# Multiplying some one-hot pairs twice: a graph network with sparse passes and attention

### What is the reference?

```python
def _gcn_conv(h, W, b, src, dst, norm):      # called three times
    h = h @ W
    msg = h[src] * norm[:, None]
    out = jax.ops.segment_sum(msg, dst, num_segments=N)
    return out + b
...
# attention
e = jax.nn.leaky_relu(eh[src] + ee + et[dst], negative_slope=NEG_SLOPE)
e_max = jax.ops.segment_max(e, dst, num_segments=N)
...
ex = jnp.exp(e - e_max[dst])
denom = jax.ops.segment_sum(ex, dst, num_segments=N)
a = ex / denom[dst]
msg = ft[src] * a[:, :, None]
rst = jax.ops.segment_sum(msg, dst, num_segments=N)
```

### What was edited?

In the sparse passes each pair's matmul is issued two times into the same bank, each time with `start=True`, so that the second writes the same product again; the semaphore is raised by the second. In attention the same is done for the odd pairs only. No wait, buffer or other instruction differs.

```diff
@@ gcn
         LAG = 4
+        TIMES = 2
@@ aggregate
-                            mm = pe.matmul(ps[cycle[s]][:, 0:F + 1], hot[:, 2 * half + h, b, :], rows[:, slot, :], start=True, stop=True)
+                            for _ in range(TIMES):
+                                mm = pe.matmul(ps[cycle[s]][:, 0:F + 1], hot[:, 2 * half + h, b, :], rows[:, slot, :], start=True, stop=True)
                             if b % 2:
                                 mm.then_inc(aggregated.h, 1)
@@ sum_pairs
-                            mm = pe.matmul(ps[4 + b % 4][:, 0:HCOLS], hot[:, u, b, :], rows[:, q % RGROUPS, b, :], start=True, stop=True)
+                            for _ in range(1 + b % 2):
+                                mm = pe.matmul(ps[4 + b % 4][:, 0:HCOLS], hot[:, u, b, :], rows[:, q % RGROUPS, b, :], start=True, stop=True)
                             if b % 2:
                                 mm.then_inc(summed.h, 1)
```

### What does the profiler show before the change?

The page is one execution under the profiler, slowest core; times in us unless marked ns, Lnnn a source line. Parts: engine busy times, 40 slices in busy tenths (PEclk is TensorE's granted clock), DMA queues, the critical chain, the costliest instruction groups (busy, mean ns, idle before and its releaser), DMA issues. The chain is left out here.

```text
span 5832.5 us, 82423 instructions
## 1 busy us (share of the span) xinstructions
PE 4472.2 (77%) x21018; PEld 3251.0 (56%) x21019; DVE 2851.9 (49%) x7377; ACT 2013.3 (35%) x5278; POOL 3458.9 (59%) x3588
## 2 busy tenths in 40 slices
PE   3777777767777777777777749999967777777898
PEld 2555555544445444544444549999945555555566
DVE  5344444434433433333333533333358888888645
ACT  3444444433433333343333324444431111111221
POOL 2777777777777776777777352222227777777001
PEclk7888888877877776787778559999978888888899
DMA  7555555566666664555444552222245555555101
GB/s 211 137 140 139 139 140 139 132 200 188 193 195 188 188 195 125 163 156 142 138 138 138 144 174 36 36 35 36 36 152 170 166 168 166 163 163 150 57 1 44
DMA packets 484768, 790.56 MB, mean 136 GB/s; under 512 B 208029, under 2 KB 337814, under 8 KB 477622
## 3 DMA queue, kind: packets, MB, share of 16 engines
q0 software_dynamic: 179904, 468.85, 31.4%
q1 hardware_dynamic: 304502, 317.59, 17.0%
HBM read 591.79 MB, written 194.31 MB: 135 GB/s over the span
## 5 line engine op out<-in xcount | busy, mean ns | idle before, releaser
L981 POOL DMA_INDIRECT rows<-node_rows,psrc x2496 | 2362.4, 946 | 813.1 <-issue 574.3
L1247 PE MATMUL ps<-rows,hot 128*128 128x257 f32 x4992 | 1843.6, 496 | 731.5 <-DMA rows<-node_rows,psrc 579.6
L1062 DVE TENSOR_TENSOR shared<-shared,ps 128x257 f32 x2496 | 1055.5, 423 | 1781.5 <-PE ps L1247 1455.1
L1247 PEld LDWEIGHTS ps<-rows,hot 128*128 128x128 f32 x4992 | 1048.0, 239 | 1401.0 <-DMA rows<-node_rows,psrc 1070.0
L2186 POOL DMA_INDIRECT rows<-attn_table,psrc x832 | 795.4, 956 | 342.4 <-issue 234.9
L1179 ACT ACTIVATE hot<-iota_f,pdl 128x128 f32<-128x128 f32 x2496 | 758.6, 388 | 54.4 <-PE ps L1247 54.1
L2479 PE MATMUL ps<-rows,hot 128*128 128x264 f32 x1664 | 547.4, 476 | 195.9 <-DVE rows L2287 139.3
L1819 POOL DMA_INDIRECT resid<-feat,slot_node x105 | 165.1, 1572 | 622.1 <-DVE feat L1834 619.1
L2479 PEld LDWEIGHTS ps<-rows,hot 128*128 128x128 f32 x1664 | 350.8, 227 | 314.1 <-DVE rows L2287 149.8
L2308 DVE TENSOR_TENSOR sums<-sums,ps 128x264 f32 x832 | 356.6, 429 | 85.8 <-PE ps L2479 22.8
L1936 PEld LDWEIGHTS ps<-feat 128*128 128x128 f32 x3360 | 393.6, 193 | 8.4 <-DVE feat L1863 2.4
(11 more groups left out here) (458 smaller groups left out, 4669.4 us busy)
## 6 DMA issues: line engine op xcount, KB each, us to landing
slot_rows<-blank SPq DMA_DIRECT2D x112, 520.0 KB, 4.7
hot_table<-hot SPq DMA_DIRECT2D x104, 512.0 KB, 4.0
hot<-hot_table SPq DMA_DIRECT2D x52, 1024.0 KB, 5.4
rows<-node_rows,psrc POOLq DMA_INDIRECT x2496, 2.8
feat<-in_edge_attr_dram SPq DMA_DIRECT2D x832, 32.0 KB
feat<-slot_rows SPq DMA_DIRECT2D x105, 130.0 KB
rows<-attn_table,psrc POOLq DMA_INDIRECT x832
node_rows<-shared SPq DMA_DIRECT2D x99, 128.5 KB, 4.3
```

Of the source, the lines that this page charges most:

```text
L981: g.indirect_dma_start(rows[:, n % RING, :], None, tables[k % 2], bass.IndirectOffsetOnAxis(ap=psrc[:, n:n + 1], axis=0)).then_inc(row_sem ...
L1062: v.tensor_tensor(row, row, ps[banks(k, i)[h * G + b]][:, 0:F + 1], ALU.add).then_inc(added.h, 1)
L1247: mm = pe.matmul(ps[cycle[s]][:, 0:F + 1], hot[:, 2 * half + h, b, :], rows[:, slot, :], start=True, stop=True)
```

### What were the times without the change?

| what | value |
|---|---|
| profiled execution | 5834.31 us, span 5832.5 us |
| PE (TensorE matmul) | 4472.2 us busy, 77% of the span, 21018 instructions |
| PEld (weight load) | 3251.0 us, 56% |
| DVE (VectorE) | 2851.9 us, 49% |
| ACT (ScalarE) | 2013.3 us, 35% |
| POOL (GpSimd) | 3458.9 us, 59% |

### What happened to the run time?

Change in run time: +0.65%.

The changed kernel takes 5870.25 us (median of 8 runs, 5866.93 to 5875.5) beside 5833.77 us for the kernel before: a ratio of 1.0065, 95% interval 1.0054 to 1.0076, or 36 us more. The profiled execution has a span of 5865.0 us against 5832.5.

What follows compares the result with a forecast made beforehand. It took GpSimd's gathers to bound the sparse passes (no change) and VectorE as attention's near limit. Attention's 52 x 0.3 = 16 us gain, less a few us of burst ends, gave 12 us less: 5820 us, range 5796 to 5868.

Steps and rivals of the forecast that it cites:

- the sparse passes are paced by GpSimd and stay as they are: Sparse passes: gathers set the pace at 19.95 us for sixteen pairs, so nothing gained or lost, within some 5 us.
- the forecast of 18 to 19 us: Sparse passes: TensorE's sixteen doubled pairs need 15 to 16 us, plus 2.6 to 3.5 us other work, under 19.95.
- the extra work holds TensorE's clock up: Sparse passes: added work fills waits for gathered rows and should hold the clock at 1.0; attention's gain assumes it stays up.
- a held clock makes sums return sooner and shortens a group by 0.3 us, 16 us in all: Attention: a group of sixteen pairs falls from 20.4 to near 20.1 us, 52 x 0.3 = 16 us, of at most 22.
- the extra products hide behind VectorE's messages: Attention: eight extra multiplications cost 3.8 us a group, mostly during VectorE's messages; only 0.2 to 0.5 us precede a wait.
- The sum: Whole kernel: attention's 16 us less, reduced by a few us of burst ends, gives 12 us less.
- The way to the slower side: Attention: clock still drops each group, spread peaks come 1 us late, 52 x 1 to 1.5 us, about 5890 us; slower 0.26.

### Why was the prediction wrong?

**The main cause.** The kernel became 36 us slower because in attention two of the eight extra products of each group of 16 pairs, those of pairs 5 and 15, lie right before an addition for which VectorE, the engine that paces attention, already waits. Two pairs with one of them doubled take TensorE 1.60 us there, without it 1.16, and VectorE's wait goes from 0.23 us to 0.67 us at both places even at the full clock. A group went from 20.54 to 21.23 us, and 51 groups make 35 us. VectorE's waits for TensorE rose from 1.13 to 1.77 us a group; its own work stayed at 19.4 us. With only those two products doubled the kernel took 5878.65 us (before: 5830.87 on the same chip); with the six others doubled and not those two, 5837.57 us. The extra products themselves make some 22 of the 35 us; the other 13 go with a clock that had fallen under the sums just ahead of pair 4 in about half of the groups (both worked out below).

**Right: the sparse passes are paced by GpSimd and stay as they are.** A gather every 1.25 us leaves TensorE room for a second product. In two stretches of 500 us TensorE was busy 465 and 457 us after the change, 18.6 and 18.3 us for sixteen pairs as against 19.95 us for their gathers, and 401 gathers fitted in each, where 400 and 401 did before. So the forecast of 18 to 19 us held, and with the sparse passes doubled alone the kernel took 5829.14 us, ratio 0.9999.

**Right in the sparse passes, and in attention only in part: the extra work holds TensorE's clock up.** The granted clock rose from 0.87 and 0.76 to 0.99 and 0.94 in two stretches of the sparse passes, and from 0.83 to 0.96 in attention. Before, it fell to 0.50 (1.2 GHz) under the sums of pairs 6 to 9 in all 47 attention groups that can be read; in the group looked at, TensorE had stood idle 2.66 us for VectorE's messages (its weighing of the gathered rows) and then 1.60 us for the candidates of the node maxima, some 2 us before the clock fell. The Trainium skill, "TensorE: Matmul & The Clock Gate", section "Part 1: The HAM clock gate", says that the throttled state is the default and activity releases it; these rows agree. After the change pairs 6 to 9 ran at the full clock in 41 of 48 groups, but in about half of the groups the clock fell under pairs 0 to 3.

**Wrong: a held clock makes sums return sooner and shortens a group by 0.3 us, 16 us in all.** This step gave the forecast its sign. At half speed the eight records of pairs 6 to 9 took 3.87 us instead of about 2.05 us, but VectorE was then busy with the node maxima (the largest score at each node, for the softmax), and in 39 groups it waited only three times at the additions that follow, 1.3 us together. GpSimd's waits for the sums, 23.7 us in 800, did not hold VectorE either, whose list of waits in these 800 us has none for gathered rows. With the six other products doubled and not those of pairs 5 and 15, four groups had the clock up in every step and took 20.36 to 20.40 us; the 38 groups of that kernel in which pairs 6 to 9 were slow took 20.47 us (median). The slow stretch was worth 0.1 us a group at most, not 0.3. The prediction saw that VectorE is the near limit and then priced TensorE's slow stretch as if it were on VectorE's path.

**Wrong: the extra products hide behind VectorE's messages, and only 0.2 to 0.5 us stand before one of its waits, that for the spread terms (each node's terms, brought to its edges).** The sum had no term for them at all. The waits that grew were those for the sums of pairs 4 and 5 and of pairs 14 and 15, and they were in the timeline before: 0.23 us, at pair 4 up to 0.63 us. Each place took the whole 0.44 us of an extra product. About as much came back once, since the spread terms start only 0.06 us later while VectorE comes to them 0.44 us later: over the 51 groups the wait for them shrank from 0.57 to 0.05 us a group. Where the clock stayed up a group took 20.91 us instead of 20.47, which is 0.44 us more, or 22 us in 51 groups (an estimate from these two means).

**The way to the slower side was named, and half of it came.** It asked for the clock to keep falling under pairs 6 to 9 and for the spread peaks (what TensorE hands back from the node maxima) to come late. No wait for the spread peaks appears in VectorE's list after the change. The clock did keep falling in about half of the groups, but under pairs 0 to 3: their twelve records took 4.3 to 4.6 us instead of 2.9, and VectorE waited up to 1.35 us at pair 4. These groups took 21.35 us, 0.44 us more than those with the clock up; they make up the rest of the 35 us, some 13. With only pairs 5 and 15 doubled, the mean clock in attention was 0.86 and the two waits themselves were longer: six records took 2.31 us instead of 1.60 in one group and the wait was 1.38 us instead of 0.67. This goes with the 48 us that two extra products alone cost, where all eight cost 35 on the same chip.

**Left open.** No kernel doubled pair 5 or pair 15 alone. Added up over the 51 groups, the wait at pairs 14 and 15 grew by 0.52 us a group, and the wait at pairs 4 and 5 by 0.72 us, of which the spread terms gave back 0.52: by this reckoning the greater part of the loss is pair 15's. Why the clock falls under pairs 0 to 3 in some groups and not in others was not tested.

### What carries over to other kernels?

Making TensorE busier to hold its clock was free in the sparse passes, where GpSimd paces, and brought nothing there either. In attention, where VectorE paces, it cost time. Look first whether any wait of the pacing engine falls in the slow stretch. If filler is put in, put it where the consumer is busy with something else, never in the step whose result the consumer already waits for. A wait of 0.23 us in the timeline was enough here to say that the place has no room. And read the clock where the pacing engine waits: in attention a mean of 0.96 hid a clock of 0.50 under one step in about half of the groups.

### What did the runs show that was not expected?

Sixteen small multiplications whose operand is addressed through registers (the spread terms) took nearly the same time at either clock. With only pairs 5 and 15 doubled, in a window at clock 1.00:

```profile
4808.64 2.05 PE L2450 MATMUL ps<-node_parts,hot_t 128*128 x16
...
4808.00:4810.00 2.00, 2.00 (x16) 1.43 (x14) 1.17 (x5) 0.00 (x0) 1.39 (x3) 1.00 0.34 85
```

Before the change, in a window at clock 0.50:

```profile
4816.93 2.12 PE L2448 MATMUL ps<-node_parts,hot_t 128*128 x16 [0.22 <-issue]
...
4817.00:4818.80 1.80, 1.80 (x15) 1.46 (x15) 1.32 (x5) 0.00 (x0) 1.19 (x3) 0.50 0.32 85
...
L2448 PEldq FUSED_REGOPS  x16: 46/46/46, 4816.8 to 4818.8; - x16
```

The last line counts the register instructions of TensorE's queue: one stands beside each multiplication (46 ns, 16 in the same 2 us). So the pace of 0.13 us each seems to be that of issue and not of the array; no run took the registers away to show it. It would be one reason why a higher mean clock gave VectorE nothing here: the wait that follows this step was 22.8 us in 39 groups at a mean clock of 0.83 and, with six extra products a group and neither pair 5 nor pair 15 doubled, again 22.8 us at 0.92.

The other is how far TensorE's busy time can rise at no cost: from 77% to 86% of the span, and in the sparse passes from 381 to 465 us of 500, without one gather less. The Trainium skill, "Trainium Kernel Development and Optimization", section "Performance Expectations", calls matmul busy time a bad metric for the distance to roofline; here the busy share rose by 9 points of the span while the time rose by 0.65%.
